# A seventh block product split once more into seven products of 256x256x256

## What was changed

In five of the eight ffn products (n = 6, 9, 12, 15, 18 of `SEQ`; in the text below these are called the split products) block product 6 is itself done by the same scheme, one level down: seven products of 256x256x256 instead of one of 512x512x512. They run as seven small blocks of 12 matmuls of 128x128 by 128x256. Four of them form a piece "7", whose blocks stand before and between the blocks of block product 5; the other three are piece "6", at the end. The weights' inner combinations are made once, from a stored copy of one weight quadrant, during product n = 3, and kept in DRAM (`wi_d`). On VectorE come `inner_sum` (operand sums), the splits of the pieces, and `part` (eviction) in place of `evict(n, EV11)`.

```diff
+IPREP_G = (2, 1, 0)[:1]
+INNER = [n for n in range(6, NG - 4) if SEQ[n][0] in (3,) and n not in IPREP ...]
+PIECES = [[0, 1, 2, 3, 4, 7, 5, 6] if n in INNER else list(range(7)) for n in range(NG)]
+def blocks(n):
+    b = [(o, m) for o in range(5) for m in range(4)]
+    if n in INNER:
+        return b + [(7, 0), (7, 1), (5, 0), (7, 2), (5, 1), (7, 3), (5, 2), (5, 3),
+                    (6, 0), (6, 1), (6, 2)]
+    return b + [(o, m) for o in (5, 6) for m in range(4)]
...
             def weight_load(q):
...
+                if n in INNER and o >= 6:
+                    e = 7 - o
...
+                    c = (4096, 3072)[e]
+                    sy.dma_start(out=WR[:, q % 3].rearrange("p h k c -> p (h k c)")[:, 0:c],
+                                 in_=wi_d[g, e, :, 0:c]).then_inc(s_wl[q % 3], 16)
...
+            def inner_block(bank, q, w, s, first):
+                for h in range(2):
+                    ps = W[bank][:, 256 * h:256 * h + 256]
+                    c = slice(128 * h, 128 * h + 128)
+                    for kk in range(2):
+                        te.matmul(ps, WI[:, q % 3, w, 0, kk, c], OI[:, q % 3, s, 0, kk],
+                                  start=(first and h == 0 and kk == 0), stop=False,
+                                  skip_group_check=True)
+                        te.matmul(ps, WI[:, q % 3, w, 0, kk, c], OI[:, q % 3, s, 1, kk],
+                                  start=False, stop=False, skip_group_check=True)
+                    for kk in range(2):
+                        mm = te.matmul(ps, WI[:, q % 3, w, 1, kk, c], OI[:, q % 3, s, 0, kk],
+                                       start=False, stop=(kk == 1), skip_group_check=True)
+                mm.then_inc(s_mm, 1)
...
+                    if n in INNER and o == 7:
+                        if m == 0:
+                            te.wait_ge(s_ev, ev_cnt(n, EV12, 0))
+                        elif m == 1:
+                            te.wait_ge(s_ev, ev_cnt(n, EV12, 1))
+                        elif m == 2:
+                            te.wait_ge(s_ev, part_cnt(n, 0))
+                        else:
+                            te.wait_ge(s_ev, part_cnt(n, 2))
+                        inner_block((0, 1, 0, 0)[m], q, (0, 2, 3, 1)[m], (0, 2, 3, 1)[m], m < 2)
...
 # VectorE, in a split product
+                if n in INNER:
+                    for i in range(3):
+                        inner_sum(n, i)
...
+                if n in INNER:
+                    lo(n, 7)
...
+                elif n in INNER:
+                    part(n, 0)
+                    part(n, 1)
+                    lo(n, 6)
+                    if le_ap is None:
+                        traw(n + 1, 0)
+                    part(n, 2)
...
+                    part(n, 3)
+                    lo(n + 1, 0)
...
+                        traw(n + 1, 1)
+                    part(n, 4)
+                    part(n, 5)
...
+                    part(n, 6)
 # and once, in product n = 3: the inner weights
+                if n == 3:
+                    iprep_s(0)
                 if n > 1:
                     evict(n, EV22)
+                if n == 3:
+                    iprep_lo_a(0)
...
+                if n == 3:
+                    iprep_lo_b(0)
```

More of the change, by code:

```diff
@@ L96, with free_cnt, split_cnt, t_cnt @@
       + [3, 4, 5, 6, 11, 12, 13, 14] + [0, 1, 2, 15, 16, 0, 1, 2])
-def mm_cnt(n, o, m):
-    return 64 + 4 * (7 * n + o) + m + 1
+IPREP_G = (2, 1, 0)[:1]
+IPREP = dict(zip((6, 9), range(1, len(IPREP_G))))
+INNER = [n for n in range(6, NG - 4) if SEQ[n][0] in (3,) and n not in IPREP
+         and (SEQ[n][0] != 1 or n > 9)]
+IW = (0, 2, 1)
+PIECES = [[0, 1, 2, 3, 4, 7, 5, 6] if n in INNER else list(range(7)) for n in range(NG)]
+PQ = [(n, o) for n in range(NG) for o in PIECES[n]]
+def blocks(n):
[4 more added lines that the diff above has]
+    return b + [(o, m) for o in (5, 6) for m in range(4)]
+MM, SPL, EVB = {}, {}, [0]
+for _n in range(NG):
+    for _b in blocks(_n):
+        MM[(_n,) + _b] = 64 + len(MM) + 1
+    for _o in PIECES[_n]:
+        for _j in range(2 if _n in INNER and _o >= 6 else 1):
+            SPL[_n, _o, _j] = len(SPL) + 1
+    EVB.append(EVB[-1] + (15 if _n in INNER else 12))
+def mm_cnt(n, o, m):
+    return MM[n, o, m]
+def free_cnt(q):
+    n, o = PQ[q]
+    return MM[n, o, 2 if n in INNER and o == 6 else 3]
+def split_cnt(n, o):
+    return SPL[n, o, 1 if n in INNER and o >= 6 else 0]
+def t_cnt(n, i):
+    return 4 * n + 4 * sum(p < n for p in INNER) + i + 1
 def sm_cnt(p, m):
     return 4 * p + m + 1
+def cp_cnt(n, c, m):
+    return 12 * n + 4 * c + m + 1
 def ev_cnt(n, i, m):
-    return 12 * n + 4 * i + m + 1
+    if i == 2 and n in INNER:
+        return EVB[n + 1]
+    return EVB[n] + 4 * i + m + 1
+def part_cnt(n, j):
+    return EVB[n] + 8 + j + 1
 EV22, EV12, EV11 = 0, 1, 2
@@ L183, in build_program @@
         WU += [SS[:, a].rearrange("p b (d c) -> p (b d) c", c=128) for a in range(2)]
-        s_vec = sem("s_vec")
+        WI = WR[:].rearrange("p r h k c -> p r (h k c)").rearrange(
+            "p r (s h k c) -> p r s h k c", s=4, h=2, k=2)
+        OI = OR[:].rearrange("p r h k c -> p r (h k c)").rearrange(
+            "p r (s h k c) -> p r s h k c", s=4, h=2, k=2)
+        TTI = TT[:].rearrange("p a (k c) -> p a k c", k=2)
+        SI = SSV.bitcast(BF16).rearrange("p a c -> p (a c)").rearrange(
+            "p (s h k c) -> p s h k c", s=4, h=2, k=2)
+        XI = XR[:, 0:2, :].bitcast(BF16).rearrange("p a c -> p (a c)").rearrange(
+            "p (s h k c) -> p s h k c", s=2, h=2, k=2)
+        TI = TT[:, 1].bitcast(BF16).rearrange("p (h k c) -> p h k c", h=2, k=2)
+        s_vec = sem("s_vec")
+        s_raw = sem("s_raw")
+        s_iw = sem("s_iw")
+        s_is = sem("s_is")
+        s_ih = sem("s_ih")
+        s_il = sem("s_il")
+        s_ia = sem("s_ia")
+        s_ib = sem("s_ib")
         s_rw = [sem(f"s_rw{i}") for i in range(3)]
@@ L260, in t_src, with quad_c, inner_src, inner_dst @@
             return [X[:, a], X[:, a], SV[:, 2], X[:, b], X[:, d], X[:, a], X[:, c]][o]
+        def quad_c(n):
+            return src_of(n)[:, (SWAP if SEQ[n][0] == 2 else range(4))[2]]
+        def inner_src(n, o, j):
+            X = quad_c(n)
+            if (o, j) == (7, 1):
+                return TTI
+            if (o, j) == (6, 1):
+                return X[:, 0:2, 0:256].unsqueeze(1)
+            h = 0 if o == 7 else 2
+            return X[:, h:h + 2].rearrange("p k (s c) -> p s k c", s=2)
+        def inner_dst(q, o, j, h):
+            a, b = (2 * j, 2 * j + 2) if (o, j) != (6, 1) else (2, 3)
+            return OI[:, q % 3, a:b, h]
         def ln_src(l):
@@ L455, in sync_program @@
                 pt = SEQ[n - 1][0] if n else 0
-                for o in range(7):
+                for o in PIECES[n]:
                     if n == 0 and o == 6:
@@ L459, in sync_program @@
                             x_second(i)
-                    weight_load(7 * n + o + 3)
+                    weight_load(PQ.index((n, o)) + 3)
+                    if o == 7:
+                        continue
+                    if n == 3 and o == 3:
+                        inner_load(0)
+                    if n == 3 and o == 6:
+                        inner_store(0)
+                    if n in IPREP and o == 0:
+                        inner_load(IPREP[n])
+                    if n in IPREP and o == 4:
+                        inner_store(IPREP[n])
                     if n == 0 and o < 4:
@@ L539, in spread @@
                     gp.wait_ge(s_md, 48)
+                    gp.wait_ge(s_ia, 16)
+                if l in (5, 7) and 3 * (l - 1) // 2 in IPREP:
+                    gp.wait_ge(s_ia, 16 * (l - 1) // 2)
                 gp.dma_start(out=mr_of(l), in_=mr_d[l % 2].partition_broadcast(128)
@@ L693, in tensor_program @@
                 le = ln_early(n)
[L694 to L698, removed]
+                for o, m in blocks(n):
+                    q = PQ.index((n, o))
+                    if m == 0:
+                        te.wait_ge(s_lo, split_cnt(n, o))
+                        te.wait_ge(s_wl[q % 3], 16 * (q // 3 + 1))
+                    if n in INNER and o == 7:
+                        if m == 0:
+                            te.wait_ge(s_ev, ev_cnt(n, EV12, 0))
[3 more added lines that the diff above has]
+                            te.wait_ge(s_ev, part_cnt(n, 0))
+                        else:
+                            te.wait_ge(s_ev, part_cnt(n, 2))
+                        inner_block((0, 1, 0, 0)[m], q, (0, 2, 3, 1)[m], (0, 2, 3, 1)[m], m < 2)
+                    elif n in INNER and o == 6:
+                        if m == 0:
+                            te.wait_ge(s_ev, ev_cnt(n, EV12, 2))
+                        elif m == 1:
+                            te.wait_ge(s_ev, part_cnt(n, 1))
+                        else:
+                            te.wait_ge(s_ev, part_cnt(n, 3))
```

(167 more changed lines are left out.)

87 lines of the change are left out of this document (74 added, 13 removed).

## The program it belongs to

```python
h = _layernorm(x) * (1 + ca) + sa
x = x + ga * attn(h)          # einsum w_in, a linear scan over t, einsum w_out
h = _layernorm(x) * (1 + cb) + sb
x = x + gb * ffn(h)

def ffn(x, weight, aux_weight1, aux_weight2, bias):
    h = jnp.einsum('btc,cd->btd', x, weight)
    h = jnp.einsum('btc,cd->btd', h, aux_weight1)
    h = jnp.einsum('btc,cd->btd', h, aux_weight2)
    return jnp.tanh(h + bias)
```

## Where the time went without the edit

| | before |
|---|---|
| median of 3 runs | 1981.6 us (1980.4 to 2325.26) |
| the profiled execution's own time | 1979.14 us |
| its span, slowest core | 1977.3 us (cores 1967.6 to 1977.3) |
| TensorE busy | 1953.1 us, 99% |
| VectorE busy | 1529.6 us, 77% |
| ScalarE busy | 1209.3 us, 61% |
| granted TensorE clock, mean of each core | 0.997 to 1.000 |
| DMA | 431.98 MB, mean 218 GB/s |
| chain that ended last | PE 92%, DMA 5%, DVE 1%, ACT 1% |

### One profiled run, no edit

How to read it: one execution, slowest core, us unless ns; L and a number is a source line. 1 busy time by engine, 2 the same in 40 slices (tenths; PEclk the granted TensorE clock), 3 DMA queues, 4 the chain that set the end, 5 groups by cost and what they waited for, 6 DMA issues and landing times.

```text
span 1977.3 us, 27433 instructions; the slowest of 8 cores (1967.6 to 1977.3 us)
## 1 busy us (share of the span) xinstructions
PE 1953.1 (99%) x9856; PEld 886.6 (45%) x9856; DVE 1529.6 (77%) x1161; ACT 1209.3 (61%) x1397; POOL 91.2 (5%) x138
## 2 busy tenths in 40 slices
PE   7999989999999999999999999999999999999998
PEld 3444434444444444444444444444444444444444
DVE  4639877988588967898688948897788958888873
ACT  5746655447755776558754686458755775435484
POOL 0000000000000000000000000000000000000000
PEclk9999989999999999999999999999999999999999
DMA  9997997965786567764875568665885568626567
GB/s 274 327 312 240 286 336 229 288 234 204 191 228 214 198 187 216 223 246 152 214 204 219 213 179 215 220 238 164 207 230 205 210 175 216 212 107 173 210 163 178
DMA packets 64404, 431.98 MB, mean 218 GB/s; under 512 B 7680, under 2 KB 7920, under 8 KB 15376
## 3 DMA queue, kind: packets, MB, share of 16 engines
q1 hardware_dynamic: 46368, 330.47, 48.7%
q0 software_dynamic: 17616, 98.70, 22.2%
q10 hardware_dynamic: 288, 1.06, 0.2%
HBM read 340.94 MB, written 89.26 MB: 218 GB/s over the span
## 4 chain that ended last, share of the span: by engine, by line
PE 92%; DMA 5%; DVE 1%; ACT 1%; issue 1%; SPq 0%; ACTq 0%; DVEq 0%
PE z L612 17%; PE z L614 17%; PE z L617 17%; PE w L612 13%; PE w L617 13%; PE w L614 13%; DMA SQ<-xt 2%; DMA XA<-wint 2%; PE w L630 1%; DMA SV<-a1t 1%; PE w L680 0%; ACT OR L1286 0%; PE z L630 0%; DVE OR L808 0%; ACT SQ L1372 0%
## 5 line engine op out<-in xcount | busy, mean ns | idle before, releaser
L612 PE MATMUL z<-OR,WR 128*128 128x512 bf16 x1632 | 619.7, 380 | 4.9 <-DVE OR L808 4.5
L614 PE MATMUL z<-OR,WR 128*128 128x512 bf16 x1632 | 619.5, 380 | 0.0
L612 PE MATMUL w<-OR,WR 128*128 128x512 bf16 x1280 | 485.9, 380 | 2.3 <-DMA WR<-ws_d 2.3
L614 PE MATMUL w<-OR,WR 128*128 128x512 bf16 x1280 | 485.8, 379 | 0.0
L617 PE MATMUL z<-OR,WR 128*128 128x512 bf16 x1632 | 419.3, 379 | 0.0
L617 PE MATMUL w<-OR,WR 128*128 128x512 bf16 x1280 | 329.2, 380 | 0.0
L612 PEld LDWEIGHTS z<-OR,WR 128*128 128x128 bf16 x1632 | 159.8, 98 | 200.9 <-issue 11.7
L617 PEld LDWEIGHTS z<-OR,WR 128*128 128x128 bf16 x1632 | 159.9, 98 | 193.2 <-issue 1.1
L614 PEld LDWEIGHTS z<-OR,WR 128*128 128x128 bf16 x1632 | 159.8, 98 | 189.9 <-issue 0.8
L808 DVE TENSOR_TENSOR OR<-YB,OR 128x2048 bf16<-128x2048 f32 x48 | 110.0, 2291 | 116.7 <-ACT OR L1286 116.4
L612 PEld LDWEIGHTS w<-OR,WR 128*128 128x128 bf16 x1280 | 125.2, 98 | 155.9 <-issue 8.0
(11 more groups left out here) (186 smaller groups left out, 2035.4 us busy)
## 6 DMA issues: line engine op xcount, KB each, us to landing
WR<-ws_d SPq DMA_DIRECT2D x168, 1024.0 KB, 6.7
XA<-x SPq DMA_DIRECT2D x32, 1024.0 KB, 14.8
SQ<-xt SPq DMA_DIRECT2D x28, 1024.0 KB, 6.8
out<-XC SPq DMA_DIRECT2D x28, 1024.0 KB, 11.4
out<-XC POOLq DMA_DIRECT2D x28, 1024.0 KB, 11.9
XC<-x POOLq DMA_DIRECT2D x21, 1024.0 KB, 10.0
SS<-mr_d POOLq DMA_DIRECT2D x14, 1024.0 KB, 6.3
XR<-wmod POOLq DMA_DIRECT2D x20, 512.0 KB, 12.0
```

The costliest lines, as they stand in the source:

```text
L612: te.matmul(ps[:], WR[:, wslot, 0, kk, c], OR[:, oslot, 0, kk, :], start=(first and kk == 0), stop=False, skip_group_check=True)
L614: te.matmul(ps[:], WR[:, wslot, 0, kk, c], OR[:, oslot, 1, kk, :], start=False, stop=False, skip_group_check=True)
```

## A guess before measuring

TensorE was taken to bound the kernel, busy 1953.1 of 1977.3 us. From 1981.6 us, 6.5 us saved and about 2 us given back for stalls and preparation made 1977.0 us, range 1972.5 to 1984.0.

## On the chip

Run time went up by 2.2%.

| | before | after |
|---|---|---|
| median | 1981.6 us | 2025.8 us (5 runs, 2018.5 to 2180.5) |
| ratio, 95% interval | | 1.0219 [1.0189, 1.0249] |
| span of the profiled execution, slowest core | 1977.3 us | 2024.0 us |
| spans of the eight cores | 1967.6 to 1977.3 us | 1990.7 to 2024.0 us |
| granted TensorE clock, by core | 0.997 to 1.000 | 0.989 to 0.998 |

The kernel became slower by 44 us; 1977.0 us was forecast. The interval of the ratio is clear of 1 and of the forecast range, but it lies on both sides of 2%.

The account below looks back on a forecast made before the run.

Parts of the forecast that it names:

- TensorE's saving: Five split products: 84 half-width matmuls at 0.108 us, 9.1 us, replace 48 taking 10.4 us; 5 x 1.3 = 6.5 us saved.
- way to the slower side: Small blocks: 98 ns weight loads not fully overlapped, pitch 0.15 us, 12.6 us a product, about 1993 us; over 2% slower 0.02.
- Most of it is hidden.: VectorE's added work, about 6 us a product, mostly fits its idle time, 5.14 us before one split and shorter elsewhere.
- 1 us of stall in a few of the products: Split products: tighter blocks, weight loads and the next first split stall some; with preparation, about 2 us given back.
- A weight load is issued about 9 us ahead, and the next product's first split must fit into the same 9 us.: New blocks: weight loads need 6.7 us to landing; next product's first split must fit behind ScalarE's tanh and scale work.
- 1 us for the weights' own preparation.: Busy early part of the kernel: preparing the inner weights was taken to cost 1 us.

## Review

### Why the prediction was wrong

Forecast were 1977.0 us, a range of 1972.5 to 1984.0 us and 0.02 for over 2% slower; the change took 2025.8 us, 1.0219 [1.0189, 1.0249] times the kernel before: far outside the range, though not settled to be over 2%.

**The main cause.** The layer norm statistics for a later chunk leave about 9 us later in each of the five split products, because in VectorE's program their variance and reciprocal now stand behind the eviction of the product's last small block and a split that follows it. Two dependent transfers (12.4 and 9.6 us), four applications and two splits follow in fixed order before the eviction that TensorE needs, and the kernel before had only about 6 us of room in that chain (the eviction began 44.9 us after the next product's start, and TensorE wanted its first part, 0.7 us of work, at 52). The kernel before with nothing but these statistics sent late took 2013.8 us, 1.0168 times the kernel before; the changed kernel with all of its work and the statistics sent early took 1997.6 us instead of 2025.8 us. The second cause is the one-time preparation of the inner weights: alone it took 1996.5 us, 1.0087 times the kernel before, 17 us more. Without the preparation the change took 2007.4 us, 1.0138 times the kernel before, so the two add up to the loss (0.87% and 1.38%, against 2.19%).

**TensorE's saving** was forecast as 1.3 us a product from a half pitch of 0.108 us. That held nearly: twelve half-width matmuls take 1.31 us, 0.109 us each, and a product saves 1.2 us. The forecast's way to the slower side, weight loads that hold the pitch at 0.15 us (1993 us), did not happen; the kernel ended on its side all the same, and 33 us beyond it, for another reason.

**"Most of it is hidden."** This step failed. The forecast counted VectorE's added work, about 6 us a product, against its idle time near the end of a product (5.14 us before one split) and took what fits as free, with 1 us of stall in a few of the products; the late statistics behind the five split products cost 28 us. The work was sized well (VectorE was busy for 1560.5 us in the change without the preparation and for 1529.6 us before, 6.2 us a product), and it did fit: with the statistics moved ahead, the same work left no wait for VectorE's eviction behind any split product. What was not looked at is what stands behind the added instructions in program order, and how much room that has; the kernel before already had VectorE waiting for these statistics, 9.6 us in six waits. The idle 5.14 us stood in front of a split whose ring slot came free 10 us before the product's end; the variance followed it directly. After the change the slot comes free 4 us before the end, and three evictions that wait for TensorE's last blocks stand in between.

**"A weight load is issued about 9 us ahead, and the next product's first split must fit into the same 9 us."** The tight place was sought at the start of the next product. On the slowest core neither a weight load nor the first split made a wait there; waits of 0.3 to 0.6 us for a copy stood one block product later. The waits of 3.5 to 5.5 us began some 52 us after the next product's start, at its block product 5.

**"1 us for the weights' own preparation."** It cost 17 us. ScalarE and VectorE waited, in order, 17.3 and 10.7 us up to the arrival of one loaded quadrant, which sent the statistics of the product in which it stands (n = 3) off 11 us late, and three stores of 1.75 MB in all made their transfer 17.3 us long on the slowest core instead of 11 us; with the stores left out the preparation cost 10 us. That the wait for the quadrant makes these 10 us is read from the trace; no run took it away.

**The clock** was not in the sum. After a wait of 3.86 us the granted clock was 0.50 for over 3 us and back at 1.00 within 7.2 us, 2.8 us lost behind 3.9 us of waiting. Behind another wait, of 3.54 us, nothing was lost. The mean clock of the slowest core fell from 0.997 to 0.989.

What stays open: the split's own worth. With both causes away it measured 0.9998 [0.9987, 1.0008], and in that kernel the square root and two changes of ScalarE's table stand in front of the product's last tanh evictions, which showed as a wait of 0.9 us of the 1.2 us saved. An order that sends the statistics early without this wait was not tried.

### What to carry to other kernels

In a kernel where every engine runs a fixed program, a place in that program is a deadline for all that stands behind it: before adding instructions that wait for TensorE, list what follows them on the same engine and trace each item to its consumer, also one product later. Idle time of an engine is room only for what can start in it; the room that counts is that of the longest chain of transfers passing through, here about 6 us of 52. And weigh a small saving on the busiest engine (6 us) against the chance of opening a gap in it, as a gap of 3.9 us cost 1.7 times its length with the lower clock behind it (one of 3.5 us cost its length alone).

### What the runs showed of the hardware

- A transfer of 8 KB (`mr_d<-NT`) issued 0.56 us behind a transfer of 1 MB on the same GpSimd queue took 12.4 us, and 17.3 us with 1.75 MB of stores from SyncE in flight. In the kernel before, such stores took 11.1 us in the median, and eight of the same size but another layout (`mr_d<-SS`), for which GpSimd had issued nothing for 9 to 43 us, took 3.1 us. The Trainium skill, page "DMA: Bandwidth & Descriptors", section "Queues, rings and completion order", says that a transfer's semaphore increment lands only after every earlier write of that DMA engine, across its queues. The shorter time without the stores (11.1 us) agrees with it; no run here took the 1 MB transfer away.
- A change of ScalarE's table took 1.28 us, with the next activation 1.29 us behind the load's start. The square root and two such changes, 2.8 us in all, set in front of a product's last tanh evictions made TensorE wait 0.9 to 1.4 us each time: evictions that had stood close to their deadline without showing a wait.
- The same change made the cores differ: spans of 1990.7 to 2024.0 us, where they had lain within 10 us. Of the five waits behind split products one core met only one and the slowest core all five, and the slowest core sets the time.
